# Two hypergraph products in high and low halves, with the node degrees applied after each product

### What does this kernel compute?

```python
x = LN(x + relu(cat(x, adj @ x / max(deg, eps)) @ W.T))          # layer 0
x = LN(x + L1(x, adj))                                            # layer 1
x = LN(x + softmax(q * (adj @ k)) * v)                            # layer 2, shortened
x = LN(x + relu(sum_k T^k x @ Wk[k] + bk[k]))                     # layer 3, K = 3

def hypergraph_conv(x, adj, W, b):                                # used twice in L1
    H = (adj != 0)
    w = adj[:, 0, :]                                              # first row
    xw = x @ W.T
    Dn = 1 / (H @ w)      where that is > 0, else 0               # node degrees
    Be = 1 / H.sum(axis=1) where that is > 0, else 0
    return Dn[:, None] * (H @ (Be[:, None] * (H.T @ xw))) + b

def L1(x, adj):
    h = relu(hypergraph_conv(x, adj, W1, b1))                     # 256 -> 512
    h = layer_norm(h, gamma, beta)
    return hypergraph_conv(h, adj, W2, b2) + x                    # 512 -> 256
```

### What does the change do?

S is kept unscaled, as a high and a low half (`ssh`, `ssl`), and so are x1 and u. `l1_sx` and `l1_y` become three fp32r products each in place of one fp32 product. The node degrees are no longer multiplied into S: the first product is multiplied by them in PSUM after it ends (`l1_sx_degrees`), the second in the addition that follows it (`l1_t`, now one instruction per tile). To save a factor of two there, gamma W2 and beta W2 are halved ahead of the loop, and the normalisation of this layer adds a quarter of epsilon. The square of the hidden layer signals per half. The order of the stages is new on all engines.

Left out of the diff below: the declarations of semaphores, the constants, the per-half signal of the square, and the new orders of ScalarE and GpSimd (in which the two new GpSimd stages and three new ScalarE stages stand).

```diff
--- before.py
+++ after.py
@@ -149,12 +149,14 @@
         dn, dmax, drec = sb("dn", [P, KN]), sb("dmax", [P, KN]), sb("drec", [P, KN])
-        dnv = sb("dnv", [P, KN])
+        dnv = sb("dnv", [P, RING, KN])
         hbh, hbl = sb("hbh", [P, KN, NO], F32R), sb("hbl", [P, KN, NO], F32R)
...
-        ss = sb("ss", [P, 2, KN, N])
+        ssh, ssl = sb("ssh", [P, 2, KN, N], F32R), sb("ssl", [P, 2, KN, N], F32R)
+        x1h, x1l = sb("x1h", [P, KN, F], F32R), sb("x1l", [P, KN, F], F32R)
+        uh, ul = sb("uh", [P, KN, F], F32R), sb("ul", [P, KN, F], F32R)
         sxh, sxl = sb("sxh", [P, KF, N], F32R), sb("sxl", [P, KF, N], F32R)
...
@@ -392,12 +394,6 @@
             def at_first(m, wait):
...
-            def whole_product(out, lhs, rhs, k_tiles):
-
-                for k in range(k_tiles):
-                    last = mm(out, lhs(k), rhs(k), k == 0, k == k_tiles - 1)
-                return last
-
             def cut(m):
...
@@ -456,7 +452,7 @@
             def l0_y(b):
-                reuse(pe, s_ss, b)
+                reuse(pe, s_dnr, b)
                 reuse(pe, s_t0, b)
...
@@ -481,8 +477,9 @@
             def l0_dn_rows(b):
...
                 ready(pe, s_dnv, b)
-                for m in range(KN):
-                    last = spread(DN_ROWS[:, cut(m)], dnv[:, m:m + 1])
+                ready(pe, s_sl, b)
+                for m in range(KN):
+                    last = spread(DN_ROWS[:, cut(m)], dnv[:, b.slot(RING), m:m + 1])
                 last.then_inc(s_dntr, 1)
...
@@ -503,12 +500,14 @@
             def l1_sx(b):
                 h = b.slot(2)
-                ready(pe, s_ss, b)
-                pe.wait_ge(s_x1, b.count(KN, KN))
+                ready(pe, s_sl, b)
+                ready(pe, s_x1h, b)
                 reuse(pe, s_u, b)
...
                 for m in range(KF):
-                    last = whole_product(tiles(B1)[:, m, :], lambda k: x1[:, k, cut(m)], lambda k: ss[:, h, k, :], KN)
+                    last = product(tiles(B1)[:, m, :], lambda k: (x1h[:, k, cut(m)], x1l[:, k, cut(m)]),
+                                   lambda k: (ssh[:, h, k, :], ssl[:, h, k, :]), KN,
+                                   low_ready=at_first(m, lambda: ready(pe, s_x1l, b)))
                 last.then_inc(s_sxmm, 1)
...
@@ -542,9 +541,11 @@
             def l1_y(b):
                 h = b.slot(2)
-                ready(pe, s_u, b)
-                for m in range(KN):
-                    last = whole_product(tiles(A1)[:, m, :], lambda k: ss[:, h, k, cut(m)], lambda k: u[:, k, :], KN)
+                ready(pe, s_uh, b)
+                for m in range(KN):
+                    last = product(tiles(A1)[:, m, :], lambda k: (ssh[:, h, k, cut(m)], ssl[:, h, k, cut(m)]),
+                                   lambda k: (uh[:, k, :], ul[:, k, :]), KN, True,
+                                   at_first(m, lambda: ready(pe, s_ul, b)))
                 last.then_inc(s_ymm, 1)
...
@@ -644,9 +645,9 @@
             stages = [
-                (l0_dn_rows, 1), (l1_v, 2), (l3_y01, 4), (l0_y, 0), (l3_p2, 4), (l1_y, 2), (l1_sx, 1), (l0_az, 0),
-                (l3_p1, 4), (l3_tr, 3), (l1_r, 1), (l2_tr, 2), (l1_s, 0), (l3_y2, 3), (l2_q, 2), (l2_agg, 2),
-                (l3_si_rows, 3), (l2_v, 2), (l2_w_rows, 2),
+                (l2_w_rows, 3), (l1_v, 2), (l0_dn_rows, 1), (l3_y01, 4), (l0_y, 0), (l3_p2, 4), (l1_sx, 1),
+                (l1_y, 2), (l0_az, 0), (l3_tr, 3), (l3_p1, 4), (l1_r, 1), (l2_tr, 2), (l3_y2, 3), (l1_s, 0),
+                (l2_q, 2), (l2_agg, 2), (l3_si_rows, 3), (l2_v, 2),
             ]
...
@@ -710,8 +711,25 @@
             def l0_x1(b):
                 reuse(act, s_x1b, b)
+                reuse(act, s_x1l, b)
+                normalise(0, x1, s_x1, b)
+
+            def l0_x1h(b):
+                act.wait_ge(s_x1, b.count(KN, KN))
                 reuse(act, s_sxmm, b)
-                normalise(0, x1, s_x1, b)
+                copy(x1h[:, :, :], x1[:, :, :]).then_inc(s_x1h, 1)
+
+            def l1_sh(b):
+                ready(act, s_smm, b)
+                if b.follows(2):
+                    act.wait_ge(s_ymm, b.before(1))
+                for m, ps in enumerate((A0, B0)):
+                    copy(ssh[:, b.slot(2), m, :], ps[:, 0:N]).then_inc(s_sh, 1)
+
+            def l1_uh(b):
+                ready(act, s_u, b)
+                reuse(act, s_ymm, b)
+                copy(uh[:, :, :], u[:, :, :]).then_inc(s_uh, 1)
...
@@ -724,7 +742,7 @@
             def l0_dn_rows(b):
                 ready(act, s_dntr, b)
-                reuse(act, s_ss, b)
+                reuse(act, s_sxd, b)
                 copy(dnr[:, :], DN_ROWS).then_inc(s_dnr, 1)
...
@@ -738,7 +756,7 @@
             def l1_sxh(b):
-                ready(act, s_sxmm, b)
+                ready(act, s_sxd, b)
                 if b.follows(1):
...
@@ -934,7 +952,7 @@
             def beta_w2():
                 dve.wait_ge(c_c2mm, 1)
-                v.tensor_copy(c2[:, :], B1[:, 0:F]).then_inc(c_c2, 1)
+                v.tensor_scalar(c2[:, :], B1[:, 0:F], 0.5, None, ALU.mult).then_inc(c_c2, 1)
...
@@ -1059,17 +1077,22 @@
                 for m in range(KN):
-                    last = v.tensor_scalar(dnv[:, m:m + 1], dn[:, m:m + 1], 0.0, drec[:, m:m + 1], ALU.is_gt, ALU.mult)
+                    last = v.tensor_scalar(dnv[:, b.slot(RING), m:m + 1], dn[:, m:m + 1], 0.0, drec[:, m:m + 1], ALU.is_gt, ALU.mult)
                 last.then_inc(s_dnv, 1)
-            def l1_ss(b):
-                ready(dve, s_dnr, b)
+            def l1_sl(b):
                 if b.follows(2):
...
                 for m, ps in enumerate((A0, B0)):
-                    last = v.tensor_tensor(ss[:, b.slot(2), m, :], ps[:, 0:N], dnr[:, :], ALU.mult)
-                last.then_inc(s_ss, 1)
-
+                    dve.wait_ge(s_sh, b.count(KN, m + 1))
+                    last = low(ssl[:, b.slot(2), m, :], ps[:, 0:N], ssh[:, b.slot(2), m, :])
+                last.then_inc(s_sl, 1)
+
+            def l1_sx_degrees(b):
+                ready(dve, s_sxmm, b)
+                ready(dve, s_dnr, b)
+                v.tensor_tensor(tiles(B1), tiles(B1), dnr[:, :].unsqueeze(1).to_broadcast([P, KF, N]),
+                                ALU.mult).then_inc(s_sxd, 1)
...
@@ -1111,7 +1135,7 @@
                 ready(dve, norms[HIDDEN].s_rs, b)
-                reuse(dve, s_ymm, b)
+                reuse(dve, s_ul, b)
                 for m, ps in enumerate((A1, B1)):
...
@@ -1121,7 +1145,10 @@
                 ready(dve, s_x1b, b)
-                v.scalar_tensor_tensor(t1[:, :, :], t1[:, :, :], 2.0, tiles(A1), ALU.mult, ALU.add).then_inc(s_t1, 1)
+                for m in range(KN):
+                    last = v.scalar_tensor_tensor(t1[:, m, :], tiles(A1)[:, m, :], dnv[:, b.slot(RING), m:m + 1],
+                                                  t1[:, m, :], ALU.mult, ALU.add)
+                last.then_inc(s_t1, 1)
...
@@ -1232,15 +1259,16 @@
             stages = [
-                (l3_leaky, 4), (shift, 0, 1), (l2_max, 3), (l1_ss, 1), (l2_sum_recip, 3), (l2_softmax, 3),
-                (l2_t, 3), (l0_h, 0), (l1_hidden_mean, 2), (l1_hidden_mean_square, 2), (l1_hidden_var, 2),
-                (l1_hidden_var_floor, 2), (row_stats, 2, 3), (l0_edge_floor, 0), (l1_u, 2), (l0_edge_recip, 0),
-                (l0_edge_high, 0), (mean_var, 2, 3), (l3_row_sum, 4), (l3_row_recip, 4), (l3_z3, 4),
-                (l0_edge_low, 0), (shift, 2, 3), (l0_zl, 0), (l1_t, 2), (row_stats, 1, 2), (mean_var, 1, 2),
-                (l1_sxl, 1), (l0_degree, 0), (shift, 1, 2), (l0_degree_recip, 0), (l0_r, 0), (l3_r, 4), (l0_t, 0),
-                (l3_t, 4), (row_stats, 0, 0), (l3_x3tl, 3), (row_stats, 3, 4), (l0_dn, 0), (l2_x2tl, 2),
-                (mean_var, 0, 0), (l0_dn_floor, 0), (l1_x2ml, 2), (mean_var, 3, 4), (l3_sji, 3), (l0_dn_recip, 0),
-                (l3_y2l, 3), (l0_dnv, 0), (l1_r1l, 0, 1), (l2_w, 2), (l1_r1l, 1, 1), (shift, 3, 4),
+                (l2_max, 3), (l3_leaky, 4), (l0_dn, 1), (l2_sum_recip, 3), (l2_softmax, 3), (l0_dn_floor, 1),
+                (shift, 0, 1), (l0_dn_recip, 1), (l0_dnv, 1), (l2_t, 3), (l1_hidden_mean, 2),
+                (l1_hidden_mean_square, 2), (row_stats, 2, 3), (l1_hidden_var, 2), (mean_var, 2, 3),
+                (l1_hidden_var_floor, 2), (l0_h, 0), (l1_u, 2), (l0_edge_floor, 0), (l0_zl, 0), (l3_row_sum, 4),
+                (l0_edge_recip, 0), (shift, 2, 3), (l3_row_recip, 4), (l0_edge_high, 0), (l3_z3, 4),
+                (l0_edge_low, 0), (l1_sx_degrees, 1), (l1_t, 2), (row_stats, 1, 2), (l0_degree, 0),
+                (mean_var, 1, 2), (l0_degree_recip, 0), (l1_sxl, 1), (l0_r, 0), (shift, 1, 2), (l3_r, 4),
+                (l0_t, 0), (l3_t, 4), (l3_x3tl, 3), (row_stats, 3, 4), (row_stats, 0, 0), (l2_x2tl, 2),
+                (mean_var, 0, 0), (mean_var, 3, 4), (l1_x2ml, 2), (l3_sji, 3), (l3_y2l, 3), (l1_r1l, 0, 1),
+                (l1_r1l, 1, 1), (l2_w, 2), (l1_sl, 0), (shift, 3, 4),
             ]
...
@@ -1304,6 +1332,14 @@
```

(44 more changed lines are left out.)

### Where does the old version spend its time?

One profiled execution on the slowest core, in us unless ns is written; L12 is line 12 of the kernel. 1 busy time (PEld: TensorE's weight loads), 2 busy tenths in 40 slices (PEclk: granted clock), 3 DMA queues, 4 the chain that ended last, 5 costly groups with the idle time before them and its releaser, 6 DMA issues.

```text
span 948.0 us, 19806 instructions
## 1 busy us (share of the span) xinstructions
PE 912.3 (96%) x6372; PEld 854.9 (90%) x6372; DVE 754.4 (80%) x3144; ACT 649.6 (69%) x1478; POOL 492.0 (52%) x645
## 2 busy tenths in 40 slices
PE   5899999999999999999999999999999999999974
PEld 4789999999999999999999999999999999999963
DVE  5578888888888888888888888888888888888763
ACT  3547777677777777776766777677677776767642
POOL 2344546655555665555565554556555455655532
PEclk9799999999999999999999999999999999999997
DMA  7110011111011111101111110111111011100000
GB/s 258 34 35 33 15 34 46 45 45 37 26 32 45 45 46 45 36 23 35 46 45 46 46 35 23 35 45 45 46 46 35 23 35 46 34 35 13 12 12 22
DMA packets 20662, 38.86 MB, mean 41 GB/s; under 512 B 2640, under 2 KB 3152, under 8 KB 20560
## 3 DMA queue, kind: packets, MB, share of 16 engines
q1 hardware_dynamic: 20560, 37.60, 13.1%
HBM read 29.21 MB, written 8.39 MB: 40 GB/s over the span
## 4 chain that ended last, share of the span: by engine, by line
PE 92%; DVE 3%; ACT 1%; POOL 1%; issue 1%; DMA 1%; SPq 0%; POOLq 0%; ACTq 0%; DVEq 0%
PE bank L380 87%; PE bank L412 3%; PE bank L405 2%; DMA b_half<-in_b 1%; POOL al L1298 0%; POOL all L1267 0%; POOL z3l L1267 0%; DVE norm_bn L870 0%; SPq L336 0%; DVE bank L1224 0%; ACT x L658 0%; DVE w3l L889 0%; DVE al L1197 0%; DVE sq L932 0%; DVE y L1215 0%
## 5 line engine op out<-in xcount | busy, mean ns | idle before, releaser
L1278 POOL TENSOR_TENSOR norm_va<-norm_mv,eps_ln 128x2 f32<-128x2 f32 x128 | 24.5, 201 | 315.6 <-DVE norm_mv L877 315.6
L1285 POOL TENSOR_TENSOR norm_rstd<-norm_va,root 128x2 f32<-128x2 f32 x128 | 87.9, 695 | 3.4
L658 ACT ACTIVATE x<-t,norm_shift,norm_rstd 128x256 f32<-128x256 f32 x128 | 69.6, 591 | 20.7 <-DVE norm_shift L884 18.2
L658 ACT ACTIVATE hbl<-ht,bel 128x256 fp32r<-128x256 f32 x64 | 29.0, 501 | 70.3 <-issue 70.3
L380 PE MATMUL bank<-w3h,x3th 128*128 128x258 f32 (+1 forms) x256 | 68.8, 350 | 2.1 <-DVE y L1231 1.1
L658 ACT ACTIVATE ath<-at 128x512 fp32r<-128x512 f32 x32 | 20.3, 635 | 69.8 <-DMA at<-in_at 69.8
L380 PE MATMUL bank<-w3h,x3tl 128*128 128x258 f32 (+1 forms) x256 | 66.4, 341 | 0.0
L380 PE MATMUL bank<-w3l,x3th 128*128 128x258 f32 (+1 forms) x256 | 66.0, 339 | 0.0
L752 ACT ACTIVATE bank<-bank,cols 128x256 f32<-128x256 f32 x128 | 51.6, 443 | 17.4 <-PE bank L380 17.2
L1298 POOL TENSOR_TENSOR al<-al,at 128x512 f32<-128x512 f32 x32 | 41.4, 1295 | 40.3 <-DVE al L1197 40.3
L380 PE MATMUL bank<-u,ss 128*128 128x256 f32 x256 | 60.7, 380 | 0.1
(11 more groups left out here) (188 smaller groups left out, 3337.4 us busy)
## 6 DMA issues: line engine op xcount, KB each, us to landing
xm<-in_xm SPq DMA_DIRECT2D x32, 257.0 KB, 2.7
xt<-in_xt SPq DMA_DIRECT2D x32, 256.0 KB, 2.6
at<-in_at SPq DMA_DIRECT2D x32, 256.0 KB, 3.0
out<-xo SPq DMA_DIRECT2D x32, 256.0 KB, 3.2
w_raw<-in_w SPq DMA_DIRECT2D x1, 768.0 KB, 7.8
x<-in_w_l SPq DMA_DIRECT2D x1, 512.0 KB, 3.2
w_raw<-in_w SPq DMA_DIRECT2D x1, 512.0 KB, 5.5
xo<-in_w SPq DMA_DIRECT2D x1, 512.0 KB, 6.0
```

Source lines behind the costliest of these rows:

```text
L658: return nc.scalar.activation(out, src, ACT.Identity, **kw)
L1278: g.tensor_tensor(norms[n].va[:, :], norms[n].var, eps_ln[:, :], ALU.add).then_inc(norms[n].s_va.sem, 1)
L1285: g.tensor_tensor(norms[n].rs[:, :], norms[n].var if n == HIDDEN else norms[n].va[:, :], root[:, :], ALU.pow).then_inc(norms[n].s_rs.sem, 1)
```

### What were the times without the change?

| | |
|---|---|
| median of 3 runs | 949.42 us (948.68 to 949.74) |
| profiled execution | 949.75 us, its span 948.0 us |
| TensorE matmul (PE) busy | 912.3 us, 96% |
| TensorE weight load (PEld) busy | 854.9 us, 90% |
| VectorE (DVE) busy | 754.4 us, 80% |
| ScalarE (ACT) busy | 649.6 us, 69% |
| GpSimd (POOL) busy | 492.0 us, 52% |
| chain that ended last | PE 92%, DVE 3%, ACT 1%, POOL 1% |
| mean granted TensorE clock | 0.985 |
| DMA | 38.86 MB, mean 41 GB/s |

### Did it help?

Run time went down by 0.94%.

The changed kernel takes 940.65 us (median of 4 runs, 938.96 to 941.33) against 949.38 us before (4 runs). The ratio is 0.9906, with a 95% interval from 0.9889 to 0.9923, so it is 0.9% faster. Its profiled execution has a span of 938.5 us against 948.0, 9.5 us less.

The account below looks back on a forecast made before the run. The prediction took TensorE to bound the kernel: 949.4 us, less 18.6 saved on the two products, plus 2 for fill, drain and small waits, gave 933 us, with a range of 928 to 942.

Parts of the forecast that it names:

- TensorE bounds the kernel: Full pipeline, 460 to 520 us: TensorE busy all 60.00 us, so shortening its stream shortens the time unless operands come late.
- The saving of 0.58 us per batch: Two products with S on TensorE: 1.43 us each in halves instead of 1.72, 18.6 us over 32 batches.
- The added work is hidden in the full pipeline: New work on ScalarE, GpSimd and VectorE stays behind TensorE; VectorE rises from 82% to about 85 to 87%.
- its other side: Full pipeline: VectorE delivers one operand late every batch, TensorE waits 1.2 us, 38 us lost, 969 us; slower had chance 0.06.
- 2 us for the fill, the drain and small waits: Pipeline ends: about 2 us lost where nothing hides the longer chains into the two products, plus small waits.
- the likely side: Whole kernel: faster than before, given a chance of 0.90.

### Why the prediction held, and which of its terms was off

**The outcome and its main cause.** The kernel was forecast at 933 us and took 940.65 us, 0.9% faster than before: a gain of 8.7 us where 16.4 were forecast. The main cause of the gain is that TensorE, which is busy without a gap in the full pipeline, has less to do: the two fp32 products with S went from 1.72 to 1.44 us each once they were made of high and low halves, and a full step from 27.73 to 27.12 us. Over 28 full steps this is 17.05 us. A kernel with the whole products but otherwise the new order has the step at 27.69 us and a span of 956.4 us against 938.5 us, so the halves account for 17.9 us there and for 16.3 us by the medians (956.98 against 940.65).

**TensorE bounds the kernel: right.** In 60 us of the full pipeline TensorE was busy 60.00 us before and after, at the full granted clock of 2.4 GHz.

**The saving of 0.58 us per batch, 18.6 us in all: near.** Measured: 0.57 us by the timeline of the two products, 0.61 us by the step, 17.9 us in all by the spans and 16.3 by the medians.

**The added work is hidden in the full pipeline: right with the new order.** VectorE was to get 1.0 us of work per batch and rise from 82% to 85 to 87% of the time. It had 51.57 us of 60 against 48.91, so the share came out, but in part by luck. Its two new pieces are 0.69 us (the multiplication) and 0.20 (the addition in two instructions), yet its busy time in the 28 full steps rose only from 645.46 to 649.38 us, 0.14 a step, as the new order alone lowers it to 632.24. Of the rise from 83.1 to 85.5% over these steps, 1.9 points come from the shorter step. With the halves in the old order of stages the kernel took 1036.94 us: the step rose to 30.12 us. There VectorE stopped for ScalarE's high half of S and passed the low half of x2 on late, for which TensorE waited 1.2 us in every full step, and the low half of u came late from GpSimd as well. That is the danger which the prediction named as its other side, one operand late in every batch by 1.2 us for 969 us; in the one placing that was run the step lost 3.0 us. In that order VectorE's sum for the degrees stands behind the low half of S, as ScalarE's high half, the low half and the sum all read S from the same PSUM banks and are kept apart in time. The Trainium skill, PSUM — Partial Sum Buffer, section "PSUM bank collisions raise a hardware error", says that two engines must not touch one bank in the same 32 partitions at once, reads included; no run here shows what happens otherwise.

**2 us for the fill, the drain and small waits: the step that failed.** It was put down to the longer chains of the halves, which nothing hides in the ends. It measured 8.4 us by the spans, 7.1 by the medians, and the new order alone is enough for it. The whole products in the new order, with none of the halves' chains, have a fill of 95.22 us against 88.88 and a drain of 85.96 against 82.59. The changed kernel has 93.40 and 85.62, so the halves add nothing to the ends in that order and take back 2.2 us of the 9.7. Gain and loss by the spans: 17.9 - 8.4 = 9.5 us. Two things stay open. The whole products need a stage that the changed kernel lacks, the multiplication of S by the degrees, and its place is part of what that kernel lost. And with the halves in the old order the ends were long too, 105.35 and 87.96 us, so that the chains cost nothing holds for the new order only.

**How the order lengthens the ends.** An order that suits the full pipeline leans on stages which don't exist yet, or no longer, in the first and last four steps. In the fill the degrees' rows now stand behind the hidden layer's products, and the next product waits for them where before it followed at once: 0.47 us in the changed kernel, 1.26 in the one with the whole products. The wait for the low half of S times x1 grew in the fill from 0.9 us to 2.2 and 3.0. In the changed kernel TensorE is idle 3.86 us longer in the fill and 0.55 longer in the drain than before, and busy 0.66 and 2.48 us longer. With the whole products the work in the ends is the same as before: of the 6.34 us more in the fill 3.75 are idle time, and 2.59 are the same work at a granted clock of 0.89 instead of 0.92. In their drain there is 0.65 us less idle time, but the granted clock is 0.85 instead of 0.91, and the same 406 instructions take 4.02 us longer. In the changed kernel the granted clock is 0.50, or 1.2 GHz, from 908.5 to 922.0 us, behind waits of 1.19, 0.43 and 1.79 us, and two matmuls take 0.44 us where the full clock takes 0.24. The Trainium skill, TensorE: Matmul & The Clock Gate, section "What's actually happening", says that the throttled clock is the default and activity releases it; the traces agree, as the clock is 1.00 over all 28 full steps and falls only in the ends, where TensorE waits longer. Not every wait lowers it: with the halves in the old order TensorE is idle for 46.2 us in the full steps, at most 1.3 us at a time, and the clock stays at 1.00. With the transposes of x3 put back alone, the drain shrank by 1.2 us to 84.46 in the profiled execution and the kernel took 939.67 us, not told apart from 940.65. What the clock costs differs between executions of one kernel, too: the whole products in the new order took 954.94 us at a mean clock of 0.987 and 958.20 at 0.976. Which of the other moves cost the rest of the fill and the drain was not tried move by move.

**The range and the chances.** 928 to 942 us held the 940.65 us, near its upper end, as the ends were sized too small. The range held by its width: the gain was little more than half of the forecast one. Faster was the likely side.

### What carries over to other kernels?

Where one engine is busy without a gap, a cheaper form of its work shows at full size in every full step, as long as the other engines' order brings the new operands in time: the same halves took 940.65 us in an order made for them and 1036.94 us in the one placing tried in the old order. Such an order is judged on the full step, so price its ends apart: with 32 batches and five in flight, 28 full steps gave 17 us and the two ends took back 7.6. Read the span in three pieces, fill, full steps and drain, and split the ends into idle time and clock. Hold such a split against the other executions of the same kernel before naming a cause, as they differ by a few us and by their clock.

### What did the runs show that was not expected?

- A drain with less idle time can take longer: with the whole products in the new order it had 18.71 us idle and 85.96 us in all, against 19.36 and 82.59 before, at a granted clock of 0.85 against 0.91 over the drain.
- The new order lowered VectorE's busy time in the full steps from 645.46 to 632.24 us with the same number of instructions; the reason stays open.
- With the transposes of x3 moved by one place the drain's granted clock was 0.92 instead of 0.86, its busy time 3.29 us less and its idle time 2.13 us more, and the kernel's time stayed the same. This is one profiled execution of each, so the move is not shown as the cause of the clock.
- The new order alone made the full step no shorter: 27.69 against 27.73 us with the whole products. What it is worth, it is worth to the halves.
